# Which engine reads the projected context values out of PSUM in a two-layer gated cross-attention kernel

## The chip, the cores and the metric

One core of a Trainium2 chip runs the whole program. The time is device microseconds (us) per execution; before the change the median of three runs was 672.33 us (671.04 to 673.13). TensorE (PE in the profile, PEld for its weight loads) multiplies and writes its results to PSUM; ScalarE (ACT) and VectorE (DVE) read PSUM and SBUF; GpSimd (POOL) and SyncE (SP) issue transfers here.

## The reference

Two layers act on `x` (4 batches, 256 tokens, 128 channels) with a context of 1601 positions and 64 channels per batch. What matters for the change is the values projection of the context in each layer's cross attention, with 16 heads of 8 channels:

```python
# layer 0: causal self attention plus cross attention, then 8 experts, top 2
kc = heads(ctx @ Wck + bck); vc = heads(ctx @ Wcv + bcv)
y  = y_self + einsum(softmax(qc kc^T * scale), vc)
x  = x + tanh(g_xattn[0]) * (y @ Wp + bp)
x  = x + tanh(g_ffn[0]) * experts0(layernorm(x))
# layer 1: cross attention alone, then 8 experts and a shared one, top 2
x  = x + tanh(g_xattn[1]) * (attention(layernorm(x), ctx) @ Wo + bo)
x  = x + tanh(g_ffn[1]) * experts1(layernorm(x))
```

## The kernel before

The work is one long stream of *phases*, one for each batch and layer: batches 0 and 1 in layer 0 (phases 0, 1), then both in layer 1 (2, 3), then batches 2 and 3 likewise (4 to 7). A phase is a list of attention *cycles*: one cycle takes 128 context positions (the last 65) and half the heads. In a cycle TensorE forms the scores (`score_cycle`, L1324), ScalarE takes their exponentials in two pieces, a wide one of 1536 columns and a narrow one of 512 (`exps`, L756), and TensorE multiplies them with the values into `acc` (`value_cycle`, L1357), one cycle behind the scores. Scores of a cycle wait for the wide exponential of the cycle before (and for the narrow one two before), so TensorE and ScalarE drive each other in a loop. After the last cycle of a group VectorE turns and normalises `acc` (`output`, L1029 to L1039).

Everything else, called *side steps*, is laid into slots between the pieces of the cycles, two slots for each cycle. The lists `FIRST`, `FIRST_REST`, `SECOND`, `MIDDLE`, `RESTART` and `FINISH` fix the order by hand, and `side_slots` spreads them over the slots by weights. During a phase they finish the layer before (layernorm, experts) and prepare the next phase: context keys (`keys`, L1509, read by ScalarE at L796), the split of the keys into a high and a low part on VectorE (`key_split`: maximum L931, minimum L933 with the bounds L917 to L923, cast L941, rest L943), which SP then transfers into the key operand (L542), and the context values. The same list is walked by every engine, each in its own order of issue; all engines issue in order, so a side step that waits holds up all that is behind it on its engine.

A *values* step is one bank of the values projection. TensorE multiplies up to four tiles of 128 context positions with the values weights (L1421 `spare<-w_cv,cxT`, 32 matmuls; the fourth step has one tile of 65), into one of two PSUM banks called `spare`. All kinds of side steps that use PSUM take these two banks by turns (`SPARE_PLACE`): TensorE waits until the bank's last reader has freed it (`spare_take`), the reader waits until it is filled (`spare_wait`) and frees it with its read (`spare_free`). ScalarE reads the values with a `Copy` activation (L806) into `v_cross`, where 8 channels of each head stand beside a column of ones, so the destination goes in runs of 8 with a step of 9. There are four values steps for each of 8 phases to be prepared, 32 in all, 24 of 128x512 and 8 of 65x128. They stand:

- in `FIRST_REST` (prologue, laid into the first slots of phase 0) between the key splits, the bound and its count;
- in `SECOND` (phase 0) blended with the key splits, ahead of the cross bound and the count;
- in `MIDDLE` (phases 1, 2, 5, 6): the first between the second and third step of the FFN's layernorm (`ln_ffn`), the second and third among the three steps of the attention layernorm (`ln_attn`), the fourth behind the cross queries;
- in `RESTART` (phases 3, 4) blended with the key splits, behind the Gelu and ahead of `gateT`.

The layernorm steps are VectorE's (statistics L885 to L893, Newton rounds L896 to L898, the normalised tokens `xn` L901); TensorE transposes `xn` (`xT_ffn`, `xT_attn`, L1421 `spare<-ident,xn`) and waits for it. The *bound* (L1527 on TensorE, L968 to L971 on VectorE) and the *count* (L1532 on TensorE, which waits for VectorE's `safe`; L978 on VectorE) decide whether a cheap softmax shift will do; both engines then load the flag and branch. `gateT` (L1558) and `gated` (L1565) belong to layer 1's experts; VectorE copies `gateT` out of its bank (L1272). VectorE reads PSUM in many other steps already (L1169, L1236, L1242, L1113 and more).

Of the kernel before, what the change touches and what calls it, by code (L numbers as in the profile page):

```python
# [11 lines left out]
ACT = mybir.ActivationFunctionType  # L12
# [6 lines left out]
H, D = 16, 8  # L19
# [98 lines left out]
def value_tiles(bank):  # L118
    return [(kt, P if kt < KT - 1 else LAST) for kt in range(4 * bank, min(4 * bank + 4, KT))]
# [140 lines left out]
def flamingo(nc, x, ctx_512, g_xattn, g_ffn, Wk, bk, Wq, bq, Wv, bv, Wck, bck, Wcq, bcq, Wcv, bcv, Wp, bp,  # L260
             gate_w, w13, w2, W1q, b1q, W1k, b1k, W1v, b1v, W1o, b1o,
             gate1, Wf1, bf1, Wf2, bf2, Ws1, bs1, Ws2, bs2, route_scale, out):
    with ExitStack() as ctx:
# [193 lines left out]
        def spare_read(eng, use):  # L457

            i, n = SPARE_PLACE[use]
            eng.wait_ge(spare_freed[i], n + 1)  # L460

        def wait_positive(eng, semaphore, value):
            if value > 0:
                eng.wait_ge(semaphore, value)
# [274 lines left out]
        @block.scalar  # L739
        def _(act):  # L740
            def exps(u):
                k = u // 2
                _, a, _, kt, _ = CYCLES[k]
                keys, _, nq = unit_place(a, kt)
                act.wait_ge(scores_ready, u + 1)
                if u % 2 == 0:
                    if k >= PROBS:
                        act.wait_ge(probs_used, k - PROBS + 1)
                    src = score_ps[0:keys, CHUNK:CHUNK + WIDE * CHUNK].rearrange("p (i c) -> p i c", c=CHUNK)
                    dst = probs[0:keys, k % PROBS, 0:WIDE * CHUNK].rearrange("p (i c) -> p i c", c=CHUNK)  # L750
                    src, dst = src[:, :, 0:PAIR * nq], dst[:, :, 0:PAIR * nq]
                else:
                    at = CHUNK * score_bank(k, WIDE)
                    src = score_ps[0:keys, at:at + PAIR * nq]
                    dst = probs[0:keys, k % PROBS, WIDE * CHUNK:WIDE * CHUNK + PAIR * nq]
                act.activation(dst, src, ACT.Exp, scale=SCALE).then_inc(probs_ready, 1)  # L756

            def side(F, step):
                kind, i = step
                use = (F,) + step  # L760
                lane = (F + 1) % LANES
                if kind == "biases":
                    act.wait_ge(loaded_qk, 16 * QK_LOADS)
                    for n in ("k", "q"):
                        act.activation(permuting(qk_w[n][:]), permuted(qk_raw[n]), ACT.Copy).then_inc(weights_ready, 1)
                    act.wait_ge(loaded_cross, 16 * CROSS_LOADS)
                    act.activation(permuting(qk_w["cq"][:]), permuted(qk_raw["cq"]), ACT.Copy).then_inc(weights_ready, 1)
                    act.activation(permuting(ck_w[0][:, 0, :]), permuted(qk_raw["ck"]), ACT.Copy)\
                       .then_inc(weights_ready, 1)
                elif kind == "key_high":  # L770
                    for n in (KB - 2, KB - 1):
                        spare_read(act, (F, "keys", n))
                    act.activation(k_parts[CROSS][:, HIGH, :], kf[:], ACT.Copy).then_inc(key_high, 1)
                elif kind == "setup":
                    act.wait_ge(loaded_setup, 16 * SETUP_LOADS)
                    act.activation(gates[:], gates_raw, ACT.Tanh).then_inc(gates_ready, 1)
                elif kind == "turn" and i < W13_TURNS + W2_TURNS:
                    k = i - W13_TURNS
                    dst = w13T[:, 4 * i:4 * i + 4, :] if k < 0 else w2T[:, 4 * k:4 * k + 4, :]
                    ps = spare_wait(act, use)  # L780
                    spare_free(act.activation(dst, ps[:], ACT.Copy), use)
                elif kind == "ctxT":

                    ps = spare_wait(act, use)
                    for rows, dst, src in turned_parts(lane, i, ps):
                        ins = act.activation(dst[rows], src, ACT.Copy)  # L786
                    ins.then_inc(context_high, 1)
                elif kind == "keys":
                    if i == 0:
                        wait_positive(act, k_split[CROSS], F + 1)  # L790
                        if F == PROLOGUE:
                            spare_read(act, (F, "biases", 0))
                    c0, c1 = context_chunks()[i]
                    bias = QB["ck" if layer_of(F + 1) == 0 else "k1"]
                    ps = spare_wait(act, use)
                    spare_free(act.activation(kf[:, c0:c1], ps[:, 0:c1 - c0], ACT.Identity,  # L796
                                              bias=qk_b[:, bias:bias + 1]), use)
                elif kind == "values":
                    if i == 0:
                        wait_positive(act, probs_used, FIRST_UNIT[max(F, 0)] // 2)  # L800
                        if F == 0:
                            spare_read(act, (F, "turn", TURNS - 1))
                    tiles = value_tiles(i)
                    k0, n, rows = tiles[0][0], len(tiles), tiles[0][1]
                    ps = spare_wait(act, use)
                    spare_free(act.activation(v_cross[lane][0:rows, k0:k0 + n, :, 0:D],  # L806
                                              ps[0:rows, 0:n * C].rearrange("p (t h d) -> p t h d", t=n, h=H),
                                              ACT.Copy), use)
                elif kind == "v_self":
                    wait_positive(act, probs_used, self_units_before(F) // 2)  # L810
                    ps = spare_wait(act, use)
                    spare_free(act.activation(v_self[:, :, :, 0:D],
                                              ps[:, 0:T].rearrange("p (t h d) -> p t h d", t=TT, h=H), ACT.Copy), use)
                elif kind == "softmax" and i == 0:
                    act.wait_ge(z_ready, F)
                    act.activation(ez[:], logits[:], ACT.Exp).then_inc(ez_ready, 1)
                elif kind == "gate":
                    if i:
                        spare_read(act, (F, "gate", i - 1))
                    else:  # L820
                        act.wait_ge(q_placed[SELF], PLACE_Q * job_number(F + 1, SELF))
                    ps = spare_wait(act, use)
                    act.activation(gate_tanh, ps[:], ACT.Tanh, scale=0.5).then_inc(tanh_ready, 1)  # L823
                elif kind == "hidden" and F == EPILOGUE and i < 2:

                    ps = spare_wait(act, use)
                    act.activation(gelu[:, 2 * i, :], ps[:, 0:T], ACT.Gelu, bias=ffn_b[:, 2 * i:2 * i + 1])
                    ins = act.activation(gelu[:, 2 * i + 1, :], ps[:, T:2 * T], ACT.Gelu,
                                         bias=ffn_b[:, 2 * i + 1:2 * i + 2])
                    spare_free(ins, use)  # L830
                    if i == 1:
                        spare_read(act, use)
                        act.sem_inc(gelu_ready, 1)
                elif kind == "gelu" and F == EPILOGUE:
                    act.wait_ge(z_ready, F)
                    act.activation(ez[:], logits[:], ACT.Exp, scale=-1.0).then_inc(ez_ready, 1)
                    shared = (F, "hidden", 2)
                    ps = spare_wait(act, shared)
                    spare_free(act.activation(sharedT[0:HID, :], ps[0:HID, 0:T], ACT.Gelu, bias=ffn_b[0:HID, 4:5]), shared)  # L839
                elif kind == "gelu":  # L840
                    act.wait_ge(z_ready, F)
                    act.activation(ez[:], logits[:], ACT.Exp, scale=-1.0).then_inc(ez_ready, 1)
                    act.wait_ge(hid1_ready, batch_of(F - 1) + 1)
                    act.activation(gelu[:], hid1, ACT.Gelu)  # L844
                    act.activation(sharedT[0:HID, :], hid1_s, ACT.Gelu).then_inc(gelu_ready, 1)

            for u, F, step in phase_slots():
                if step:
                    side(F, step)
                elif u < 2 * len(CYCLES):  # L850
                    exps(u)

        @block.vector
        def _(dve):
# [268 lines left out]
            def side(F, name, groups):  # L1123
# [79 lines left out]
                        signs(CROSS)  # L1203
                elif kind == "key_split":
                    key_split(F, i)
                elif kind == "bound":
                    bound(use, i)
                    if i == SELF and F != PROLOGUE:
# [410 lines left out]
```

## Time and profile before

| | |
|---|---|
| median of three runs | 672.33 us (671.04 to 673.13) |
| profiled execution | 673.36 us |
| its span, first to last instruction | 671.3 us |
| mean granted TensorE clock | 0.953 of full speed |
| ScalarE's 32 reads of the values | 16.7 us busy |
| VectorE busy | 338.2 us |
| ScalarE's exponentials | 432.4 us busy, idle before them 95.4 us |

The profile shows one execution. In a timeline line stand the start in the span, the time from the start of the first instruction to the end of the last in the group, the engine, the line of the kernel, the operation, what it writes and reads, the shape and the count; in brackets, how long the engine was idle before it and what ended this idle time. In a table of groups stand, behind the bar, the busy time in us and the mean of one in ns, then the idle time before them and what ended most of it.

### The profile page before, as it was taken

To read this page: it belongs to the slowest core of one execution; us is meant where nothing else is said; L and a number is where in the kernel's file an instruction comes from. 1 tells how busy PE (TensorE), PEld (TensorE's weight loads), DVE (VectorE), ACT (ScalarE), POOL (GpSimd) and SP (SyncE) were. 2 spreads that over 40 slices of the span, in tenths; PEclk is the share of its full clock that TensorE was granted. 3 is DMA by queue.
4 is the path that set the end of the run, shared out by engine and by line. 5 is a ranking of instruction groups with operands and counts; after the bars stand their busy time and mean duration, and the time that the engine had idled before them with its cause. 6 is when DMAs were issued, how large, how long until landed. Compare 5 with 4: busy or idle time off the path is not lost. (4 is left out here: it accounts for less than half of the span.)

```text
span 671.3 us, 24053 instructions
## 1 busy us (share of the span) xinstructions
PE 556.1 (83%) x10635; PEld 314.9 (47%) x10635; DVE 338.2 (50%) x1034; ACT 505.1 (75%) x613; POOL 11.6 (2%) x32
## 2 busy tenths in 40 slices
PE   3669898899979998697978878889988999787746
PEld 2456553555535563344544445455544565333423
DVE  6561372585536754457435572276543775223143
ACT  2359998777798678698776897877789777899732
POOL 3000000000000000000000000000000000000000
PEclk9599998999999999899988989999999999999787
DMA  5374124003020041120401104000410031100000
GB/s 166 106 260 120 33 87 152 2 3 141 11 67 2 3 150 36 25 88 2 154 18 56 33 2 154 9 3 2 149 35 3 3 112 40 36 2 1 2 9 12
DMA packets 30191, 38.43 MB, mean 57 GB/s; under 512 B 10408, under 2 KB 26374, under 8 KB 30086
## 3 DMA queue, kind: packets, MB, share of 16 engines
q1 hardware_dynamic: 29510, 35.30, 16.0%
q8 instruction: 85, 1.39, 0.9%
q0 software_dynamic: 576, 1.57, 0.7%
q14 instruction: 20, 0.16, 0.1%
HBM read 6.77 MB, written 0.52 MB: 11 GB/s over the span
## 5 line engine op out<-in xcount | busy, mean ns | idle before, releaser
L756 ACT ACTIVATE probs<-score_ps 128x1536 f32<-128x1536 f32 (+1 forms) x448 | 432.4, 1011 | 95.4 <-PE score_ps L1324 80.9
L1357 PE MATMUL acc<-probs,vo 128*9 128x256 f32 (+1 forms) x3328 | 223.3, 386 | 17.7 <-ACT probs L756 10.1
L1324 PE MATMUL score_ps<-qo,ko 32*128 32x256 f32 (+1 forms) x1664 | 106.3, 329 | 37.4 <-ACT probs L756 32.8
L1357 PEld LDWEIGHTS acc<-probs,vo 128*9 128x9 f32 (+1 forms) x3328 | 81.5, 91 | 94.9 <-ACT probs L756 17.9
L1324 PEld LDWEIGHTS score_ps<-qo,ko 32*128 32x128 f32 (+1 forms) x1664 | 62.4, 182 | 111.2 <-ACT probs L756 84.2
L1421 PE MATMUL spare<-xT,w13T 128*32 128x256 f32 x1024 | 68.0, 383 | 4.6 <-DVE y L1111 2.3
L1029 DVE STREAM_TRANSPOSE turned<-acc 128x512 f32<-128x512 f32 x24 | 17.2, 717 | 63.4 <-PE acc L1357 63.2
L1421 PEld LDWEIGHTS spare<-xT,w13T 128*32 128x32 f32 x1024 | 28.8, 109 | 27.4 <-DVE hidT L1236 4.8
L1236 DVE SCALAR_TENSOR_TENSOR hidT<-qp_self,spare 128x512 f32<-128x512 f32 x32 | 22.0, 688 | 25.0 <-ACT qp_self L823 23.8
L1421 PE MATMUL spare<-w2T,hidT 128*32 128x128 f32 x1024 | 34.2, 274 | 0.2
L1242 DVE SCALAR_TENSOR_TENSOR hidT<-hidT,spare 128x512 f32<-128x512 f32 x32 | 22.0, 687 | 22.8 <-PE spare L1421 22.3
L1421 PE MATMUL spare<-w_cv,cxT 128*32 128x128 f32 (+1 forms) x816 | 31.1, 291 | 0.0
L1421 PEld LDWEIGHTS spare<-w2T,hidT 128*32 128x32 f32 x1024 | 27.6, 110 | 6.9 <-DVE hidT L1242 2.2
L1183 DVE TENSOR_TENSOR cxT<-spare,cxT 64x512 fp32r<-64x512 f32 (+2 forms) x20 | 9.8, 489 | 41.3 <-ACT cxT L786 40.6
L823 ACT ACTIVATE qp_self<-spare 128x512 f32<-128x512 f32 x32 | 19.0, 595 | 12.6 <-PE spare L1421 12.6
L796 ACT ACTIVATE kf<-spare,qk_b 128x512 f32<-128x512 f32 (+1 forms) x32 | 19.0, 598 | 11.6 <-PE spare L1509 11.5
L1421 PEld LDWEIGHTS spare<-w_cv,cxT 128*32 128x32 f32 (+1 forms) x816 | 24.7, 117 | 5.2 <-issue 0.5
L1509 PE MATMUL spare<-cxT,w_ck 128*128 128x512 f32 (+1 forms) x64 | 21.8, 430 | 2.6 <-DVE w_ck L1142 2.0
L1421 PE MATMUL spare<-ident,xn 128*32 128x128 f32 x256 | 11.7, 307 | 10.6 <-DVE xn L901 10.6
L1113 DVE SCALAR_TENSOR_TENSOR y<-spare,combine,y 128x128 f32<-128x128 f32 x56 | 17.0, 346 | 6.5 <-PE spare L1421 6.5
L806 ACT ACTIVATE vo<-spare 128x512 f32<-128x512 f32 (+1 forms) x32 | 16.7, 521 | 3.3 <-PE spare L1421 2.9
L1357 PE MATMUL acc<-probs,vo_self 128*9 128x256 f32 (+1 forms) x256 | 15.0, 357 | 2.2 <-DVE turned L1029 2.2
(191 smaller groups left out, 523.4 us busy)
## 6 DMA issues: line engine op xcount, KB each, us to landing
ko<-kp_cross SPq DMA_DIRECT2D x26, 800.5 KB, 5.8
raw<-in_L_ffn_w_weight SPq DMA_DIRECT2D x12, 256.0 KB, 3.3
qo<-qp_cross SPq DMA_DIRECT2D x24, 128.0 KB, 2.3
cx<-in_ctx SPq DMA_DIRECT2D x4, 384.0 KB
qo_self<-qp_self SPq DMA_DIRECT2D x12, 128.0 KB, 2.1
ko_self<-kp_self POOLq DMA_DIRECT2D x12, 128.0 KB, 2.5
qo<-zeros SPq DMA_DIRECT2D x8, 128.0 KB, 3.0
xs<-in_x SPq DMA_DIRECT2D x4, 128.0 KB, 2.6
```

What stands on the lines that cost most here:

```text
L756: act.activation(dst, src, ACT.Exp, scale=SCALE).then_inc(probs_ready, 1)
L796: spare_free(act.activation(kf[:, c0:c1], ps[:, 0:c1 - c0], ACT.Identity, bias=qk_b[:, bias:bias + 1]), use)
L806: spare_free(act.activation(v_cross[lane][0:rows, k0:k0 + n, :, 0:D], ps[0:rows, 0:n * C].rearrange("p (t h d) -> p t h d", t=n, h=H), ACT ...
L823: act.activation(gate_tanh, ps[:], ACT.Tanh, scale=0.5).then_inc(tanh_ready, 1)
L1029: dve.transpose(turned[:].rearrange("p n b w -> p (n b w)"), acc[:]).then_inc(acc_read, 1)
L1113: ins = dve.scalar_tensor_tensor(ffn[lane][:, t, :], src, combine[:, t, e:e + 1], ffn[lane][:, t, :], ALU.mult, ALU.add)
L1236: spare_free(dve.scalar_tensor_tensor(hidT[:, i % 2, :, :].rearrange("p c t -> p (c t)"), gate_tanh, 1.0, ps[:], ALU.add, ALU.mult), use)
L1242: spare_free(dve.scalar_tensor_tensor(hid, hid, 0.5, ps[:], ALU.mult, ALU.mult), use)
L1324: mm = pe.matmul(score_ps[0:keys, at:at + nq], k_op[rows, PAIR * g + n, kt * P:kt * P + keys], q_op[rows, PAIR * g + n, q0:T], start=(n == ...
L1357: mm = pe.matmul(acc[32 * i:32 * i + D + 1, T * n + q0:T * n + T], v_op[0:keys, kt, h, :], probs[0:keys, k % PROBS, at:at + nq], start=(kt ...
L1421: mm = pe.matmul(out[c:d], w[:, c:d], x, start=start, stop=stop, skip_group_check=True)
L1509: mm = pe.matmul(ps[:, 0:c1 - c0], ck_w[layer_of(F + 1)][:, n, :], cxT[lane][:, c0:c1], start=(n == 0), stop=(n == 1))
```

## The change

The branch for `values` moves from ScalarE's list of side steps to VectorE's, with its waits; the activation with `Copy` becomes VectorE's `tensor_copy`. Source, destination, shapes, the order of the side steps and the banks stay.

```diff
@@ scalar: side @@
-                elif kind == "values":
-                    if i == 0:
-                        wait_positive(act, probs_used, FIRST_UNIT[max(F, 0)] // 2)
-                        if F == 0:
-                            spare_read(act, (F, "turn", TURNS - 1))
-                    tiles = value_tiles(i)
-                    k0, n, rows = tiles[0][0], len(tiles), tiles[0][1]
-                    ps = spare_wait(act, use)
-                    spare_free(act.activation(v_cross[lane][0:rows, k0:k0 + n, :, 0:D],
-                                              ps[0:rows, 0:n * C].rearrange("p (t h d) -> p t h d", t=n, h=H),
-                                              ACT.Copy), use)
@@ vector: side @@
                 elif kind == "key_split":
                     key_split(F, i)
+                elif kind == "values":
+                    if i == 0:
+                        wait_positive(dve, probs_used, FIRST_UNIT[max(F, 0)] // 2)
+                        if F == 0:
+                            spare_read(dve, (F, "turn", TURNS - 1))
+                    tiles = value_tiles(i)
+                    k0, n, rows = tiles[0][0], len(tiles), tiles[0][1]
+                    ps = spare_wait(dve, use)
+                    spare_free(dve.tensor_copy(v_cross[lane][0:rows, k0:k0 + n, :, 0:D],
+                                               ps[0:rows, 0:n * C].rearrange("p (t h d) -> p t h d", t=n, h=H)), use)
```

## Rows read from the trace of the kernel before

**Rows 1.** The page's first part: busy time, share of the span, instructions of each engine.
```profile
PE 556.1 (83%) x10635; PEld 314.9 (47%) x10635; DVE 338.2 (50%) x1034; ACT 505.1 (75%) x613; POOL 11.6 (2%) x32
```

**Rows 2.** Table of groups by form, ScalarE's reads of the values.
```profile
L806 ACT ACTIVATE vo<-spare 128x512 f32<-128x512 f32 x24 | 14.5, 602 | 3.1 <-PE spare L1421 2.9
...
L806 ACT ACTIVATE vo<-spare 65x128 f32<-65x128 f32 x8 | 2.2, 278 | 0.1
```

**Rows 3.** Table of waits: who waited for whom, us in total, times, longest.
```profile
ACT probs L756 <- PE score_ps L1324: 80.9, 95, 4.6
...
PE spare L1421 <- DVE xn L901: 10.6, 9, 4.5
```

**Rows 4.** Timeline of phase 6, attention layernorm with the second and third values.
```profile
563.91 0.60 ACT L806 ACTIVATE vo<-spare 128x512 f32<-128x512 f32 x1
...
564.39 1.94 ACT L756 ACTIVATE probs<-score_ps 128x512 f32<-128x512 f32 x2
...
566.56 0.60 DVE L901 TENSOR_SCALAR xn<-xs,mv,rstd 128x128 f32<-128x128 f32 x2
...
567.22 0.65 PE L1421 MATMUL spare<-ident,xn 128*32 128x128 f32 x16 [0.51 <-DVE xn L901]
...
568.34 1.94 ACT L756 ACTIVATE probs<-score_ps 128x1536 f32<-128x1536 f32 x2 [1.03 <-PE score_ps L1324]
```

**Rows 5.** Table of groups by form, VectorE operations that bound the copy's price.
```profile
L1242 DVE SCALAR_TENSOR_TENSOR hidT<-hidT,spare 128x512 f32<-128x512 f32 x32 | 22.0, 687 | 22.8 <-PE spare L1421 22.3
L1029 DVE STREAM_TRANSPOSE turned<-acc 128x512 f32<-128x512 f32 x24 | 17.2, 717 | 63.4 <-PE acc L1357 63.2
...
L1169 DVE COPY xT<-spare 128x256 f32<-128x256 f32 x16 | 6.8, 425 | 17.1 <-PE spare L1421 16.8
...
L910 DVE CAST qp_cross<-qf_cross 128x256 fp32r<-128x256 f32 x8 | 2.4, 294 | 0.3
```

**Rows 6.** Timeline of phase 1, TensorE behind the FFN's layernorm.
```profile
129.99 0.65 PE L1421 MATMUL spare<-ident,xn 128*32 128x128 f32 x16 [0.46 <-DVE xn L901]
```

**Rows 7.** Timeline of phase 1, attention layernorm.
```profile
180.28 0.60 DVE L901 TENSOR_SCALAR xn<-xs,mv,rstd 128x128 f32<-128x128 f32 x2
...
181.62 0.62 PE L1421 MATMUL spare<-ident,xn 128*32 128x128 f32 x16
```

**Rows 8.** Timeline of phase 0, third values batch, key minimum and count.
```profile
96.63 1.82 DVE L933 TENSOR_REDUCE k_range<-kf 128x1 f32<-128x1601 f32 x1
97.01 1.06 PE L1421 MATMUL spare<-w_cv,cxT 128*32 128x128 f32 x32
...
103.72 0.23 PE L1532 MATMUL spare<-ones,safe 16*1 16x1 f32 x4
```

**Rows 9.** Timeline of the prologue, transfer of the split keys and its user.
```profile
38.51 2.54 SPq L542 DMA_DIRECT2D ko<-kp_cross  x3
...
47.65 0.51 PE L1324 MATMUL score_ps<-qo,ko 32*128 32x256 f32 x8 [3.32 <-DMA ko<-kp_cross]
```

**Rows 10.** Timeline of phase 3, behind the Gelu, key split, gate copy, `gated`.
```profile
316.32 1.05 PE L1357 MATMUL acc<-probs,vo 128*9 128x256 f32 x16 [3.39 <-ACT probs L756]
...
320.38 1.83 DVE L943 TENSOR_TENSOR kp_cross<-kf,kp_cross 128x1601 fp32r<-128x1601 f32 x1
...
322.37 0.42 DVE L1272 COPY xn<-spare 9x256 f32<-9x256 f32 x1 [0.16 <-PE spare L1558]
...
324.20 1.06 PE L1565 MATMUL spare<-ident,combine 128*32 128x128 f32 x32
```

**Rows 11.** Phase 4: timeline, then a window (us; PE, PEld, DVE, ACT, POOL busy; PEclk).
```profile
395.75 0.51 PE L1324 MATMUL score_ps<-qo,ko 32*128 32x256 f32 x8 [3.78 <-ACT probs L756]
...
397.99 1.91 PE L1421 MATMUL spare<-w_cv,cxT 128*32 128x128 f32 x32
...
404.88 0.42 DVE L1272 COPY xn<-spare 9x256 f32<-9x256 f32 x1 [2.53 <-PE spare L1558]
...
396.00:400.00 4.00, 3.93 (x60) 2.37 (x60) 3.72 (x10) 2.53 (x5) 0.00 (x0) 0.57 0.01 4
```

## The prediction

> **What bounds the kernel now.** I read the engine totals first [rows 1]: TensorE is busy for 83% of the span, ScalarE for 75%, VectorE for 50%. That alone would call this change a relief: it takes work from a busy engine and gives it to a half idle one. The table of instruction groups gives the size: 24 reads of 128x512 at 602 ns and 8 of 65x128 at 278 ns [rows 2].
>
> The table of waits then says who holds whom [rows 3]. ScalarE and TensorE wait for each other: the exponentials waited 80.9 us for scores, and TensorE waited 10.6 us for the normalised tokens `xn`, which VectorE makes. The totals cannot say which of these waits lies beside the values steps, so I went through the timeline around all 32 reads, stage by stage. Each stage turned out to be bound by one of four things: VectorE's layernorm, VectorE's key split, a transfer that waits for the key split, or ScalarE. Only the last gains.
>
> **The prices.** A read costs ScalarE less than its duration, since the next instruction starts before it has ended: 563.91 to 564.39, or 0.48 us [rows 4]. All 32 are thus worth at most 24 x 0.48 + 8 x 0.28 = 13.8 us, if every one lay on the path.
>
> VectorE shows no plain copy of 512 elements out of PSUM. The nearest row is a two-operand operation of that size out of PSUM, 687 ns [rows 5]. The copy of 256 elements out of PSUM took 425 ns and a cast of as many from SBUF 294 [rows 5]. If the cast goes at twice the rate, 131 ns is half of what 256 elements cost, so 512 at the copy's rate come to 425 + 262 = 687. I take 0.69 us, and 0.3 for the small form (half of the copy's elements: 425 - 131). The lower end is the cast's rate: 294 + 131 = 425 ns, 0.43 us, and 0.23 for the small form. The higher end is the dearest VectorE operation of this size out of PSUM, the block transpose at 717 ns [rows 5].
>
> The Trainium skill, "VectorE: DVE Perf Modes", section on the perf-mode tier table, allows a `tensor_copy` with a PSUM operand up to twice the basic rate; by it the price would be that lower end, and the sum below 6.8 us in place of 11. The 425 ns row speaks for the basic rate.
>
> **Part by part.** A phase prepares the next one, so the reads stand in eight places: the prologue, whose rest runs in phase 0, and phases 0 to 6.
>
> *Layernorm stages (phases 1, 2, 5, 6).* `values 0` goes between the second and third step of the FFN's layernorm. TensorE already waits there for `xn`: 0.46 us in phase 1 [rows 6], and the same four times, once in each of these phases. The chain grows by one read and nothing covers it: +0.69 us each. `values 1` and `values 2` go into the three steps of the attention layernorm. In phases 2 and 6 TensorE waits 0.51 us for `xn` on its own row and ScalarE idles 1.03 after it [rows 4]: +2 x 0.69 = 1.38 each. In phases 1 and 5 `xn` was ready at 180.28 + 0.60 = 180.88 and TensorE took it up only at 181.62 [rows 7]. With two reads it is ready at 182.26, so 0.04 for the handover and 182.30 - 181.62 = 0.68 each. TensorE has its second values batch done by the time VectorE comes to read it, so that read adds no wait of its own. `values 3` falls into a VectorE idle stretch before the bound: nothing; without that cover, 0.3. What ScalarE saves here only lengthens its wait for the scores. Sum: 2 x (0.69 + 0.68) + 2 x (0.69 + 1.38) = 6.9 us.
>
> *Phase 0.* The order on VectorE becomes read 0, key maximum, reads 1 and 2, key minimum, read 3, key split. Read 2 waits for TensorE's third batch, done at 97.01 + 1.06 = 98.07 [rows 8], and the key minimum, which started at 96.63 [rows 8], is queued behind it: 98.07 + 0.69 = 98.76, 2.1 us late. Read 3 adds 0.3. The bound and the safety test come 2.4 us later, and so does TensorE's `count`, which started at 103.72 [rows 8]. TensorE issues in order and waits there for VectorE, with the next scores behind it: +2.4 us. ScalarE saves next to nothing here, since its exponentials start as soon as their scores are there.
>
> *Prologue.* Reads 0 and 1 come before the key split, so the transfer of the split keys, issued at 38.51, goes out 2 x 0.69 = 1.4 us later on SP's queue. TensorE waited 3.32 us for just this transfer at 47.65 [rows 9]: +1.4 us. Reads 2 and 3 delay the shift (split, then two transfers behind the keys on the same queue) by about 1.7; I count 1.4 and keep the other 0.3 for the range. GpSimd's queue carries the self keys, split ahead of all reads: nothing. The weight loads that follow on SP's queue go out later by the same 1.4, but so does TensorE, which uses them: nothing more. In later phases the first use of the keys lies far behind their transfer: nothing; without that cover, the 2.4 us of read time ahead of the split.
>
> *Phase 3.* VectorE runs the router's ranking, then the four reads blended with the key split, all without a gap: 3 x 0.69 + 0.3 = 2.4 us more. The key split ended at 320.38 + 1.83 = 322.21; it ends at 324.6, the gate copy (322.37 for 0.42) at 325.0, and TensorE's `gated` needs the bank that this copy frees: 325.05 against 324.20 [rows 10], +0.85 us. Ahead of it TensorE sat idle 3.39 us until the exponentials returned after the Gelu [rows 10], with read 0 between the Gelu and the table load: 0.48 us earlier, but then given back at `gated`.
>
> *Phase 4.* The same blend with wider spacing: VectorE idled 2.53 us before the gate copy at 404.88 [rows 11], so its 2.4 us are covered; without this cover they would cost what they cost in phase 3. The 0.48 us before the table load is kept: -0.5.
>
> *Banks.* The reads alternate over two spare PSUM banks. VectorE's later release holds no batch up by these times: in phase 3, the tightest, TensorE's fourth batch needs the bank of the second read, and comes a full cycle of scores after it. Nothing; if it were tight, up to one read, 0.69.
>
> Sum: 6.9 + 2.4 + 1.4 + 0.85 - 0.5 = 11.0 us. The profiled execution took 673.36 us, of which 671.3 is its span; it lies 1.0 above the median of the runs shown, 672.33. So 684.4 for it, and 683.3 against the median.
>
> **Clock.** After an idle stretch of 3.78 us in phase 4 a values batch of TensorE took 1.91 us, twice its usual 1.06, and the granted clock of 396 to 400 is 0.57, mostly the lower level [rows 11]. After 3.39 us in phase 3 it did not fall. The phase 4 idle shrinks to 3.30, so the clock may stay at 2.4 GHz and give back two batches of 0.85, 1.7 us; the new waits of phase 0 may lose as much. I set both at nothing and keep 1.7 each way.
>
> **Rivals.**
> 1. *ScalarE's relief decides: faster.* Place: the wait of the scores on the exponentials, all through. If the freed 13.8 us shorten the loop and the copies cost 6.8 (the 0.43 price), the change gains 7.0: 665.3. It decides once more than half of the ScalarE time proves to be on the path. For it: the exponentials follow each other without a gap between these stages. Against it: right behind the reads ScalarE idles and waits for TensorE [rows 4]. The Trainium skill, "TensorEngine Tiling (Array Packing)", section on the PSUM bottleneck, advises to use both ScalarE and VectorE for PSUM evacuation, which speaks for this case; in this kernel VectorE already does much of it. Chance 0.05.
> 2. *The cover is larger than I see: small.* The stalls after layernorm are made up again because TensorE and ScalarE run ahead until the next one. Then the 6.9 drops out: 672.33 + 4.1 = 676.4; with the cheap copy phase 3's 0.85 also goes, and phase 0 and the prologue shrink by 0.8: 674.8; with the clock of phase 4 kept besides, 673.1. Against it: in these places each engine is found waiting for the next, so nothing runs ahead. Chance 0.09, of which 0.05 ends within 0.3%.
> 3. *The new waits cost the clock.* Two more stretches at 1.2 GHz, 1.7 us each: 686.7. For it: such stretches follow long waits already. Chance 0.08.
>
> **How the numbers follow.** My forecast has 0.78. Its time is 683.3. Its low end: the cheap copy gives 0.9 (prologue) + 2.1 (phase 0) + 1.7 (phases 1 and 5) + 2.6 (phases 2 and 6) + 0 (phase 3) - 0.5 = 6.8, and 1.7 for the clock leaves 5.1: 677.4. Its high end: 11.0 + 0.3 + 1.7 = 13.0, and the dearer copy's 0.03 on some 14 counted reads, 13.4: 685.7. The range takes in the first time of rival 2 below, 676.4, and rival 3 above, 686.7; left out are rival 1 and the rest of rival 2, 0.10, and what else I may have missed. Faster by over 0.3% (2 us, about what a measurement can tell from no change): 0.05; within it 0.05; slower 0.90.
>
> **What would show it.** In the changed profile: a group of copies of `vo` on VectorE near 690 ns; TensorE's wait for `xn` near 17 us in place of 10.6; `count` in phase 0 waiting about 2.4 us for the safety test; the wait for the first cross keys starting and ending later by 1.4; `gated` in phase 3 waiting for the gate copy. Wrong it would be if those waits stay and the score loop tightens, or if copies show about 430 ns.

## The result and the profile after

The changed kernel takes 686.01 us (median of 4 runs, 683.92 to 688.0), the kernel before 671.68 beside it: 2.1% slower, ratio 1.021 with a 95% interval of 1.0171 to 1.0249. Six more executions of the same kernel (the last experiment) gave 1.0205 [1.0157, 1.0253]. The comparisons leave disturbed executions out. The profiled execution took 685.01 us with a span of 683.0 and a mean granted clock of 0.946 (before: 673.36, 671.3 and 0.953), so the two traces differ by 11.7 us, the medians by more.

The totals moved as the change says: from 505.1 to 492.7 for ScalarE, from 338.2 to 354.3 for VectorE [rows 1]. The page's first part, after:

```profile
PE 561.6 (82%) x10635; PEld 316.2 (46%) x10635; DVE 354.3 (52%) x1066; ACT 492.7 (72%) x581; POOL 11.6 (2%) x32
```

The groups by form show the copies that took the place of [rows 2]:

```profile
L1203 DVE COPY vo<-spare 128x512 f32<-128x512 f32 x24 | 16.6, 691 | 2.3 <-PE spare L1420 1.1 <-DVE q_sign L951 0.2
...
L1203 DVE COPY vo<-spare 65x128 f32<-65x128 f32 x8 | 2.3, 286 | 1.1 <-PE spare L1420 0.4
```

And the table of waits (who waited for whom, us in total, times, longest) shows where the time went. The first and third lines answer to [rows 3]:

```profile
ACT probs L756 <- PE score_ps L1323: 100.8, 110, 3.2
...
PEld spare L1420 <- DVE xn L890: 21.8, 11, 4.9
...
PE spare L1420 <- DVE xn L890: 16.6, 11, 4.5
...
PEld spare L1531 <- DVE safe L960: 6.8, 6, 2.7
```

TensorE now waits 16.6 us for the normalised tokens instead of 10.6, and ScalarE waits 100.8 us for scores instead of 80.9. The 12.4 us that ScalarE is busy less came back as waiting, and 7.5 us more with them.

The stage of [rows 4], phase 6's attention layernorm, in the timeline of the changed kernel:

```profile
573.99 0.69 DVE L1203 COPY vo<-spare 128x512 f32<-128x512 f32 x1
...
574.60 0.15 DVE L885 TENSOR_TENSOR rs_t<-rstd 128x2 f32<-128x2 f32 x1
...
575.76 0.69 DVE L1203 COPY vo<-spare 128x512 f32<-128x512 f32 x1
576.37 0.15 DVE L885 TENSOR_TENSOR rs_t<-rstd 128x2 f32<-128x2 f32 x1
...
576.94 0.60 DVE L890 TENSOR_SCALAR xn<-xs,mv,rstd 128x128 f32<-128x128 f32 x2
...
577.60 0.64 PE L1420 MATMUL spare<-ident,xn 128*32 128x128 f32 x16 [1.71 <-DVE xn L890]
...
578.73 1.94 ACT L756 ACTIVATE probs<-score_ps 128x1536 f32<-128x1536 f32 x2 [2.72 <-PE score_ps L1323]
...
579.72 1.93 PE L1356 MATMUL acc<-probs,vo 128*9 128x256 f32 x16
```

Read three things here. Both copies stand inside VectorE's Newton rounds, and each costs the chain 0.61 us, from its start to the next start. TensorE's wait for `xn` is 1.71 us in place of 0.51 and ScalarE's wait behind it 2.72 in place of 1.03. And the `acc` matmuls right behind the longer wait take 1.93 us for 16, where the same group usually takes 1.05: the clock fell. The view of windows gives the granted clock (last but two of the columns; 1.00 is 2.4 GHz, 0.50 is 1.2):

```profile
128.00:132.00 4.00, 2.91 (x72) 1.76 (x64) 3.55 (x16) 3.84 (x4) 0.00 (x0) 1.00 0.01 4
135.20:138.40 3.20, 3.20 (x36) 1.47 (x32) 1.28 (x5) 2.10 (x4) 0.00 (x0) 0.50 0.02 5
575.00:578.00 3.00, 1.29 (x36) 0.60 (x24) 2.30 (x10) 1.00 (x2) 0.00 (x0) 1.00 0.00 0
579.00:582.00 3.00, 3.00 (x30) 1.06 (x28) 1.61 (x5) 1.67 (x2) 0.00 (x0) 0.50 0.00 0
```

In phase 1 and in phase 6 it is at the upper level up to the lengthened wait and at the lower one behind it. In the trace of before neither place has such a stretch, and neither has one in the second trace of the changed kernel (g4, the last experiment).

The attention layernorms of phases 1 and 5 hold a wait that the prediction had ruled out. Here VectorE comes to the second copy before TensorE has that batch ready, and waits 0.26 us in phase 1 (0.28 in phase 5):

```profile
184.58 0.69 DVE L1203 COPY vo<-spare 128x512 f32<-128x512 f32 x1 [0.26 <-PE spare L1420]
...
186.42 0.64 PE L1420 MATMUL spare<-ident,xn 128*32 128x128 f32 x16 [0.56 <-DVE xn L890]
```

Phase 0, in answer to [rows 8]: the third read, the key minimum behind it, and `count`, which now waits 2.23 us for the safety test:

```profile
97.99 0.69 DVE L1203 COPY vo<-spare 128x512 f32<-128x512 f32 x1 [0.58 <-PE spare L1420]
...
98.59 1.81 DVE L922 TENSOR_REDUCE k_range<-kf 128x1 f32<-128x1601 f32 x1
...
105.74 0.23 PE L1531 MATMUL spare<-ones,safe 16*1 16x1 f32 x4 [2.23 <-DVE safe L960]
```

Prologue, in answer to [rows 9]: the transfer is issued 1.14 us later and the scores that need it start 1.18 later. In this trace that costs nothing in the end: the `acc` matmuls ahead of the wait run at 1.2 GHz (1.92 us), where before the clock fell behind the wait, and two cycles on the difference is back to 0.0 us. In g4's trace it is 3.1 us there.

```profile
39.65 2.56 SPq L542 DMA_DIRECT2D ko<-kp_cross  x3
...
44.51 1.92 PE L1356 MATMUL acc<-probs,vo_self 128*9 128x256 f32 x16
...
48.83 0.51 PE L1323 MATMUL score_ps<-qo,ko 32*128 32x256 f32 x8 [1.49 <-DMA ko<-kp_cross]
```

Phase 3 after its Gelu, in answer to [rows 10]. TensorE's idle time shrank from 3.39 to 2.91 as predicted, but here the clock fell behind it, as it did not before: 1.90 and 1.93 for groups that take 1.05. This is not put down to the change: in e1 and e3 below, whose phase 3 is unaltered, the same groups took 1.89 and 1.93 behind the old wait of 3.39.

```profile
323.88 1.90 PE L1356 MATMUL acc<-probs,vo 128*9 128x256 f32 x16 [2.91 <-ACT probs L756]
...
325.56 1.93 PE L1420 MATMUL spare<-w_cv,cxT 128*32 128x128 f32 x32
```

Phase 4, in answer to [rows 11]: idle 3.31 in place of 3.78, and the values batch behind it is still slow.

```profile
403.95 0.51 PE L1323 MATMUL score_ps<-qo,ko 32*128 32x256 f32 x8 [3.31 <-ACT probs L756]
...
405.98 1.96 PE L1420 MATMUL spare<-w_cv,cxT 128*32 128x128 f32 x32
```

### The profile page after: what moved, and what is told of

Same layout as the page of the kernel before. It is cut to its first block and busy times, and to the rows that moved or that the text cites. A ratio compares the mean times of both kernels' runs of the same rounds, so it can differ in the third digit from the quotient of the medians.

```text
span 683.0 us, 24067 instructions
## 1 busy us (share of the span) xinstructions
PE 561.6 (82%) x10635; PEld 316.2 (46%) x10635; DVE 354.3 (52%) x1066; ACT 492.7 (72%) x581; POOL 11.6 (2%) x32
## 5 line engine op out<-in xcount | busy, mean ns | idle before, releaser
L756 ACT ACTIVATE probs<-score_ps 128x1536 f32<-128x1536 f32 (+1 forms) x448 | 431.5, 1010 | 120.4 <-PE score_ps L1323 100.8
L1356 PE MATMUL acc<-probs,vo 128*9 128x256 f32 (+1 forms) x3328 | 226.4, 390 | 17.5 <-ACT probs L756 9.7
L812 ACT ACTIVATE qp_self<-spare 128x512 f32<-128x512 f32 x32 | 19.0, 595 | 12.4 <-PE spare L1420 12.4
L1420 PE MATMUL spare<-ident,xn 128*32 128x128 f32 x256 | 11.4, 300 | 16.6 <-DVE xn L890 16.6
L1203 DVE COPY vo<-spare 128x512 f32<-128x512 f32 (+1 forms) x32 | 18.9, 590 | 3.4 <-PE spare L1420 1.6
L1420 PEld LDWEIGHTS spare<-ident,xn 128*32 128x32 f32 x256 | 6.5, 115 | 22.5 <-DVE xn L890 21.8
```

Of the source, the lines that this page charges most:

```text
L1203: spare_free(dve.tensor_copy(v_cross[lane][0:rows, k0:k0 + n, :, 0:D], ps[0:rows, 0:n * C].rearrange("p (t h d) -> p t h d", t=n, h=H)), use)
L1356: mm = pe.matmul(acc[32 * i:32 * i + D + 1, T * n + q0:T * n + T], v_op[0:keys, kt, h, :], probs[0:keys, k % PROBS, at:at + nq], start=(kt ...
L1420: mm = pe.matmul(out[c:d], w[:, c:d], x, start=start, stop=stop, skip_group_check=True)
```

## The experiments

Twelve kernels ran, in three sets of four (e, f and g), each beside runs of the kernel before. Differences in us below are the ratio's, with its 95% interval, times before's median in that set (673.18, 672.61, 673.64). Where a step of a trace is given, the two traces were lined up by the start of the same cycle's wide exponential on ScalarE, and the step is what that difference grew by.

### One place at a time

The edit, the same for four kernels: both engines have a `values` branch and a condition picks one (in part; the comments are not the kernel's).

```diff
-                elif kind == "values":                           # ScalarE
+                elif kind == "values" and not on_vector(F, i):
...
+                elif kind == "values" and on_vector(F, i):       # VectorE, the branch of the change
...
+def on_vector(F, i):
+    return F == PROLOGUE                          # e1
+    return F == 0                                 # e2
+    return F > 0 and layer_of(F - 1) == 0         # e3: phases 1, 2, 5, 6
+    return F > 0 and layer_of(F - 1) == 1         # e4: phases 3, 4
```

> VectorE reads only in the prologue (4 of the 32 reads), ScalarE does the rest. Predicted term: 1.4 us slower than before. Rival A (the wait for the first cross keys grows by 1.2, but the stretch at 1.2 GHz that followed it falls inside it): 0 within 0.5 us. Rival B (ScalarE's relief): 1.7 us faster.

> VectorE reads only in phase 0 (4 of 32). Predicted term: 2.4 us slower than before, with TensorE's wait of its count matmul for the safety test at about 2.3 us. Rival B (ScalarE's relief): 1.7 faster.

> VectorE reads only in phases 1, 2, 5 and 6 (16 of 32), where the reads stand among the layernorm steps. Predicted term: 6.9 us slower than before; by the terms read from the trace of the changed kernel 6.3 (0.60 four times, 0.78 twice, 1.19 twice). Rival C (the new waits of TensorE also bring stretches at 1.2 GHz): 8 to 10 us slower, and a lower mean granted clock than before's. Rival B (ScalarE's relief): 7 faster.

> VectorE reads only in phases 3 and 4 (8 of 32). Predicted terms: 0.85 slower in phase 3, 0.5 faster in phase 4, 0.35 slower in sum. Rival C (clock): up to 1.7 either way on top of it, run by run. Rival B (ScalarE's relief): 3.4 faster.

| VectorE reads in | predicted | measured | clock of the profiled run |
|---|---|---|---|
| prologue | +1.4 | +0.5 [-1.6, +2.7] | 0.950 |
| phase 0 | +2.4 | +3.7 [+1.6, +5.9] | 0.951 |
| phases 1, 2, 5, 6 | +6.9 | +7.7 [+4.9, +10.4] | 0.939 |
| phases 3, 4 | +0.35 | -0.9 [-2.5, +0.7] | 0.955 |

The sum is 11.0, which is the prediction's sum, and the order of the places is the predicted one. That the sums agree so closely is luck, since the four intervals together leave some 4 us either way. No place shows ScalarE's relief. The steps in the traces are sharper than the times. In e3 the steps at the eight waits, net of what ScalarE gained just ahead of them, are 0.59 at each of the four FFN layernorms, 0.77 and 0.78 at the attention layernorms of phases 1 and 5, 1.18 and 1.19 at those of phases 2 and 6: 6.3 us. In the changed kernel they are 0.60 or 0.61, 0.77 and 0.78, and 1.19: also 6.3. In e2 the step at `count` is 2.2. TensorE's waits for `xn` in e3 (10.6 us before) and for the safety test at `count` in e2 (none before):

```profile
PE spare L1439 <- DVE xn L909: 15.7, 11, 4.5
```

```profile
105.94 0.23 PE L1550 MATMUL spare<-ones,safe 16*1 16x1 f32 x4 [2.24 <-DVE safe L979]
```

For the prologue, the scores behind the transfer start 1.2 us later in e1 (48.81 against 47.65), as in the changed kernel. What becomes of that is not settled: two cycles on, e1 stands at +1.1 us against before, the changed kernel at 0.0 in one trace and +3.1 in the other, and four kernels whose prologue is unaltered (e2, e3, e4, and g1 below) at +0.1, +1.3, -1.2 and -1.1, as a stretch at 1.2 GHz falls differently. The rival on record for e1, in which the wait takes in the slow stretch, is thus what the changed kernel's first trace shows, and e1's own does not.

For phase 3, e4 shows the predicted wait, without a slow stretch around it. Its timeline:

```profile
313.43 1.05 PE L1375 MATMUL acc<-probs,vo 128*9 128x256 f32 x16 [2.92 <-ACT probs L764]
...
321.81 0.42 DVE L1290 COPY xn<-spare 9x256 f32<-9x256 f32 x1
...
322.38 1.08 PE L1583 MATMUL spare<-ident,combine 128*32 128x128 f32 x32 [0.80 <-DVE xn L1290]
...
332.60 0.42 PE L1439 MATMUL spare<-ws,xn 73*32 73x128 f32 x5 [0.85 <-issue]
```

TensorE's `gated` waits 0.80 us for the gate copy, which VectorE reaches without idle time. The steps are -0.7 behind the Gelu and +1.3 at `gated`: +0.6 in sum, predicted 0.85. The last line is another matter, told at the end.

### The copies left out, and ScalarE's reads left out

In f3 VectorE, in f4 ScalarE waits for each batch and frees its bank, but copies nothing in phases 1 to 6.

```diff
                     ps = spare_wait(dve, use)       # f4: act, in the kernel before
+                    if F > 0:
+                        dve.sem_inc(spare_freed[SPARE_PLACE[use][0]], 1)
+                        return
```

> The changed kernel, with VectorE's reads of phases 1 to 6 left out (24 of 32): VectorE still waits for each batch and releases the bank, but copies nothing, so later batches attend over the values of the first two. If the length of the copy in VectorE's chain is the cost (the prediction), the terms of phases 1, 2, 5 and 6 go, and what is left is the prologue and phase 0, less what ScalarE no longer does in phases 3 and 4: 1 to 3 us slower than before. If the cost is the order (VectorE now waits for TensorE's batches), 8 us slower or more remain.

> The kernel before, with ScalarE's reads of phases 1 to 6 left out (24 of 32): ScalarE still waits for each batch and releases the bank. This bounds what relief of ScalarE alone can bring. By the prediction (only the reads behind the Gelu in phases 3 and 4 lie on the path): 1 us faster, at most 2. By the rival in which ScalarE's relief decides: 18 x 0.48 + 6 x 0.28 = 10.3 us faster.

f4 decides the first rival: +0.3 us [-2.0, +2.6], where ScalarE's relief would have given -10.3. Its page and its waits:

```profile
PE 555.2 (83%) x10635; PEld 315.4 (47%) x10635; DVE 337.8 (50%) x1034; ACT 496.4 (74%) x589; POOL 11.6 (2%) x32
```

```profile
ACT probs L756 <- PE score_ps L1327: 89.8, 105, 4.4
...
PE spare L1424 <- DVE xn L904: 10.4, 9, 4.5
```

ScalarE is busy for 8.7 us less and waits for scores for 8.9 us more (89.8 against 80.9 [rows 3]). The two gains that were expected, behind the Gelu of phases 3 and 4, are in its trace as steps of -0.7 each; later in the same phases it lost 0.8 and 2.1 again, at waits named "issue" (last section) and, in phase 4, in a stretch at 1.2 GHz, so the time shows neither.

f3 came out at +4.9 us [+3.0, +6.9], above the 1 to 3 that I had expected, and below the 8 of the other theory. The wait for `xn` is back where it was before the change:

```profile
PE spare L1423 <- DVE xn L890: 10.1, 9, 4.5
```

So the copy's length makes most of the layernorm terms. Not all: with no copy at all, the steps are still 0 to 0.15 at the FFN layernorms, 0.22 in phases 1 and 5 and 0.28 in phases 2 and 6, 1.3 us in sum. In phases 2 and 6 VectorE idles for 0.17 and 0.18 us, usually 0.04, at the two places where it only waits for a bank and frees it. In phases 1 and 5 it now waits for TensorE's second batch:

```profile
182.32 0.16 DVE L885 TENSOR_TENSOR rs_t<-rstd 128x2 f32<-128x2 f32 x1 [0.76 <-PE spare L1423]
```

Phase 0, which f3 leaves as the change has it, makes 2.1 more (1.8 at `count` and 0.3 behind it), and the two Gelus of phases 3 and 4 give back 0.7 each. These steps come to 2.0, and f3's trace is 2.1 us behind before's at its last exponential; but its execution, 674.68, was one of the three fastest of twelve (median 678.19). The rest of the 4.9 no trace shows; the prologue and the clock are open.

### The clock

Idle matmuls (weights `ident_bf`, results overwritten) go into the spare bank of the next batch, ahead of a wait, to keep TensorE at work:

```diff
+            def fill(ps, n):
+                for _ in range(n):
+                    pe.matmul(ps[:, 0:PAIR * P], ident_bf[:], later_bf[:].rearrange("p n q -> p (n q)"),
+                              start=True, stop=True, skip_group_check=True)
...
+                ps = spare_take(pe, use)
+                fill(ps, FILL.get(use, 0))
                 if kind == "ctxT" and i == 0:
                     pe.wait_ge(c_in, 32 * batch_of(F + 1) + 32)
...
-                ps = spare_take(pe, use)
```

> The changed kernel, with idle matmuls (128x128 by 256, bf16, results overwritten) on TensorE in front of the waits that the change lengthened and of the long waits of phases 3, 4 and 7 and the end, into the spare bank of the batch that follows. If the 3 us by which the medians exceed the sum of the waits are stretches at 1.2 GHz after these waits: fewer such stretches between 60 and 620 us than in the changed kernel (9 there), and a median 2 to 4 us below the changed kernel's 686. If the clock is no part of it: 686, or more where the added matmuls outlast the waits.

> VectorE reads in phases 3 and 4 only, with the same idle matmuls, fewer of them where the waits are shorter. If the clock follows TensorE's waits: 2 to 5 us faster than before, from the stretches at 1.2 GHz that phases 3, 4 and 7 and the end lose. If not: as without them, 0.9 faster.

f1 took +7.7 us [+5.0, +10.5] against before, where the changed kernel took 14; its median of 680.3 is 5.7 below 686.0, its profiled clock 0.967 in place of 0.946. It fills old waits as well. In f2, which fills these in the same places, that gained nothing; in g3 below, where those of the Gelus are filled at another place, it gained 3.9. So by f2 most of f1's gain falls to the lengthened waits, by g3 less than half of it, and the intervals of 2 to 3 us leave that open. Between 60 and 620 us its trace has two stretches at 1.2 GHz, that of the changed kernel eight (six in that of before; my expectation miscounted nine). Phase 1, where the changed kernel had one behind the wait, first f1, then the changed kernel:

```profile
133.52 0.83 PE L1316 MATMUL spare<-later_bf,ident_bf 128*128 128x256 bf16 x6
...
134.64 0.64 PE L1433 MATMUL spare<-ident,xn 128*32 128x128 f32 x16 [0.29 <-DVE xn L896]
...
136.67 1.07 PE L1433 MATMUL spare<-xT,w13T 128*32 128x256 f32 x16
...
137.56 1.05 PE L1369 MATMUL acc<-probs,vo 128*9 128x256 f32 x16
```

```profile
132.62 0.65 PE L1420 MATMUL spare<-ident,xn 128*32 128x128 f32 x16 [1.06 <-DVE xn L890]
...
134.56 1.44 PE L1420 MATMUL spare<-xT,w13T 128*32 128x256 f32 x16
...
135.75 1.95 PE L1356 MATMUL acc<-probs,vo 128*9 128x256 f32 x16
...
137.46 1.59 PE L1420 MATMUL spare<-xT,w13T 128*32 128x256 f32 x16
```

With the wait filled, 16 `acc` matmuls take 1.05 us instead of 1.95, and the step there is -1.7 us. The same happens behind `count` in phase 0 (-1.1) and in phase 6 (-0.95). f2, with VectorE's reads in phases 3 and 4 alone, gained nothing, 0.0 [-2.2, +2.2], though its clock rose to 0.971: its 16 idle matmuls ahead of phase 7's first scores cost 1.25 us there, since no wait was left to cover them, and those ahead of `count` another 1.2 (against kernels without a slow stretch there). In these kernels filling paid only inside a wait.

> VectorE reads in phases 1, 2, 5 and 6 only, as in e3_layernorms, with idle matmuls on TensorE (5, in two places 9) in front of the eight waits for the normalised tokens that these reads lengthen, and nowhere else. If the waits alone cost 6.3 us and the rest of e3's 8.9 is stretches at 1.2 GHz behind them: 6 to 7 us slower than before, and no stretch at 1.2 GHz within 10 us behind these eight waits. If the clock is no part of it: 8 to 9 us slower still.

> VectorE reads in phases 3 and 4 only, with idle matmuls in front of the long waits that were there before the change (start of phases 3 and 4, the Gelu of phases 3, 4 and 7, two waits at the end), placed where they outlast no wait. If the stretches at 1.2 GHz behind these waits lie on the path: 3 to 6 us faster than before. If not: 0 to 1 faster.

> The kernel before with the same idle matmuls as g2_phases34_fill2. It tells the part of the matmuls from the part of the reads: 2 to 5 us faster than before if the clock pays, 0 if not; g2 is then 0.5 to 1 us faster than this one.

> The changed kernel itself, unaltered, for more executions beside before's: if the time of an execution follows its mean granted clock as before's do (some 4 to 5 us for each 0.01), executions of the changed kernel at before's usual clock of 0.953 take 9 to 10 us more than before's, and the median is above that only by its lower clock. If the extra 3 us are waits, they stand at an equal clock too: 13 to 14.

g1 is half inconclusive. Its trace has no stretch at 1.2 GHz within 10 us behind any of the eight waits. But the time, +7.5 us [+4.2, +10.8], does not tell 6 to 7 from 8 to 9, nor itself from e3's 7.7: filling the eight lengthened waits alone gained nothing that can be measured. The traces of the two are further apart than their times, since e3's execution was the slowest of its six and g1's the fastest.

g3 is the clearest: the kernel before with idle matmuls in its old waits is faster by 3.9 us [2.2, 5.7], ratio 0.9942 [0.9916, 0.9968]. Phase 4 of g3, in answer to [rows 11]:

```profile
388.42 1.26 PE L1315 MATMUL spare<-later_bf,ident_bf 128*128 128x256 bf16 x10
...
395.45 0.51 PE L1333 MATMUL score_ps<-qo,ko 32*128 32x256 f32 x8 [2.46 <-ACT probs L760]
...
396.89 1.06 PE L1430 MATMUL spare<-w_cv,cxT 128*32 128x128 f32 x32
```

The values batch takes 1.06 us instead of 1.91, and the step there is -1.6 us. So the clock term of the prediction had the right size for one place. g2, the same matmuls with VectorE's reads in phases 3 and 4, is at -1.6 [-3.6, +0.3], neither the 3 to 6 us faster than before nor the 0.5 to 1 us ahead of g3 that I had expected: moving those reads gains nothing that can be measured. g3 beats both kernels.

g4, the changed kernel again, took +13.8 us [+10.6, +17.0]. With its ten executions the time can be set against each execution's mean granted clock. Before's 77 executions run from 667.4 us at 0.960 to 678.7 at 0.946, on a line of 4.6 us for each 0.01; the ten of the changed kernel from 683.1 at 0.952 to 688.8 at 0.937, 3.4 for each 0.01. At 0.950 the lines are 9.2 us apart (683.55 against 674.31), at 0.945 8.6; the medians are 13.8 apart (686.9 at 0.941, 673.1 at 0.953). That fits about 9 us of waits and 4 to 5 of clock. It is a relation, not a price, since a longer wait may also lower the mean clock, and it hangs on few points: two of the ten executions lie at 0.946 or above. That the slow stretches cost time is shown by f1 and g3.

## Why the prediction was right, and where it was not

The direction, the main mechanism (VectorE's chains, for which TensorE waits) and the range held: 683.3 was forecast within 676.4 to 686.7, and 686.0 was measured, near the upper end. As a difference 11.0 us was forecast and 14.3 measured (11.5 to 16.7), so the forecast is somewhat short; its own high end was 685.7, and the range holds because it takes in the third rival's 686.7. By its own steps:

**Price.** 0.69 us for the large form and 0.3 for the small one; measured 691 and 286 ns. The lower end, 0.43, falls. The Trainium skill, "VectorE: DVE Perf Modes", section "Why PSUM operands drop a tier", says that a PSUM operand leaves fp32 at the basic rate; the trace agrees, at 691 ns for 512 elements against 425 for 256 [rows 5].

**Layernorm stages.** 6.9 predicted, 6.3 measured. I charged a copy with its whole duration, where its successor starts 0.61 us after it; for ScalarE I had taken start to start. That gives the 0.60 for 0.69 and the 1.19 for 1.38. Phases 1 and 5 went the other way, 0.77 for 0.68. There the step "TensorE has its second values batch done by the time VectorE comes to read it" was wrong: the copy waited 0.26 us for it (184.58), and 0.61 + 0.26 + 0.61, less the 0.70 of slack, gives 0.78.

**Phase 0.** 2.4 predicted, 2.2 in the traces of e2 and of the changed kernel, in the form predicted, `count` waiting for the safety test.

**Prologue.** The transfer and the scores behind it came 1.1 to 1.2 us late, predicted 1.4. That this reaches the end is not shown: e1 measured +0.5 [-1.6, +2.7], and the two traces of the changed kernel stand at 0.0 and +3.1 two cycles on.

**Phases 3 and 4.** +0.6 in e4's trace for +0.85 in phase 3, and -0.7 for -0.5 behind phase 4's Gelu; the two together are within what the measurement can tell from nothing.

**Clock.** This step failed. I set it at nothing, with 1.7 us either way, and named only phase 4 and the new waits of phase 0. The first reading, that the clock might stay up in phase 4, did not come true (405.98, 1.96 us), and it rested on too little: behind the same wait of 3.39 us in phase 3 the clock stayed up in the trace of before and fell in those of e1 and e3. The change made new waits behind the layernorms. Those of 1.06 us in phase 1 and 1.71 us in phase 6 were followed by slow stretches in the first trace of the changed kernel, with steps of 1.7 and 0.95; in g4's trace none of the eight was, in e3's one, in phase 5. What the traces agree in is the sum: between 60 and 620 us the three with the layernorm reads on VectorE and no idle matmuls (the changed kernel twice, and e3) are at 1.2 GHz for 31, 31 and 38 us, the six others without idle matmuls (before, e1, e2, e4, f3, f4) for 20 to 24. So the third rival, more slow stretches, at 686.7, came closest, and should have carried more than 0.08, as part of the forecast; that they stand right behind the new waits is shown for some of them only. How much of the medians' difference is clock is settled only within the intervals; 4 to 5 us is the likeliest, by the executions set against their clock.

**Rivals.** ScalarE's relief is refuted by f4. The rule of the Trainium skill that spoke for it, "TensorEngine Tiling (Array Packing)", section on the PSUM bottleneck, to use both engines for PSUM evacuation, did not help here: the copy went from an engine whose time was covered into chains that TensorE waits for. The larger cover is refuted by e3, whose eight steps all stand in its trace.

## What to carry to other kernels

Ask of a moved operation not which engine is less busy but whose in-order chain it enters, and who waits for the end of that chain; leaving the operation out on the old engine, with its handshake kept, tells in one run whether there is anything to gain. Where TensorE must wait, count the clock as part of the wait's price, because the work behind it may run at half speed (1.93 us for 1.05 in phase 6). If the waits can't be removed, idle matmuls inside them, sized to end before the wait does, brought this kernel 0.6%.

## What was not expected of the hardware

Executions of one and the same kernel differ by 1.7%, from 667.4 to 678.7 us, and the time goes with the mean granted clock; in kernels that leave a place unaltered, a slow stretch is there in one trace and not in another, worth 1.1 us at phase 0's `count`, 1.8 us in phase 3 and over 1 us in the prologue. Effects of 1 us have to be read from steps of the traces, with the slow stretches in view.

TensorE's waits named "issue" move as well. In e4 one of 0.85 us stands at 332.60 and there is none in phase 4, where before has one of 1.20 us at the same step (413.17), in the middle of the same matmuls; e4's trace gained 1.6 us there and lost 1.2 in phase 3, with the same instructions. What causes them I did not try to find.
